# A GRU with routed experts on one core: what stands between the last time step and the first expert, and the preparation ahead of the steps

## The diff under test

The change does six things. The states are turned and the logits' shares added ahead of the branch on the flag, with the flag read in between; the loop, if taken, turns them again. The first W1 is loaded after step 24 into buffers that are free by then (`gi_full`, `carried`, `wb`), its peaks are found between the shares, and its low parts are made in 16 pieces inside waits of the search and after it. The turned rows go back into `hs` and are stored from there in pieces of 512 bytes, the probabilities in a store of their own in pieces of 16 bytes. The token list is made by groups: 128 columns of one-hot instead of 512, and 16 matmuls instead of 64. A gather has a semaphore for each group of 128 tokens. In the preparation all of x has one scale, found before the first gates are kept, and the split pieces of W_hh and of the gates are spread otherwise over the steps.

```diff
+        tokT = hx[:, NG * (ROW + D) + HID_RING * CAP: ...]
+        def rows(n):
+            return hs[:, :, 2 * n + 1:2 * n + 3, :].rearrange("p (b k) l c -> p b k (l c)", b=2)
+        slots = gi_full[:, 0:2, :]...
+        first_w1 = ((3, 0, gi_full[...]), (3, GI_RING * GCOLS, carried[...])) + tuple(
+            (c, 0, wb[:, c * H:(c + 1) * H]) for c in range(3))
-        WHH_AT = {5: (0, 1), 6: (2, 3), 7: (4, 5), 8: (6, 7), 13: (8, 9), 14: (10,), 15: (11,)}
+        WHH_AT = dict(zip((0, 1, 5, 6, 7, 8, 13, 14, 15, 16, 17, 18), range(WHH_PIECES)))
 # SyncE
+            for n in range(1, NC_ - 1):
+                sp.dma_start(xT[:, n, :, :], ...)          # all of x ahead of W_hh
...
+            sp.wait_ge(S["gi_kept"], 12 * NC_)
+            sp.wait_ge(S["gi_low"], 8 * NC_)
+            sp.wait_ge(S["zh_done"], KD * FIRST)
+            for n, (c, start, dst) in enumerate(first_w1):
+                sp.dma_start(dst, w_src[W1][0, :, c, start:start + dst.shape[1]]).then_inc(S["first_w1_loaded"][n], 16)
             sp.wait_ge(S["gru_over"], 1)
-            load(W1, 0, 0)
+            for k in range(KD):
+                for v in range(2):
+                    sp.dma_start(rows_dst[v, :, :, k * P:(k + 1) * P],
+                                 hs[v * COLS:(v + 1) * COLS, k, 1:L + 1, :].rearrange("p (n l) c -> p n (l c)", l=2)
+                                 ).then_inc(S["rows_stored"], 16)
             sp.wait_ge(S["probs_in"], 1)
-            for n in range(0, NT, ROWS_B):
-                sp.wait_ge(S["rows_copied"], n + ROWS_B)
-                for v in range(2):
-                    sp.dma_start(rows_dst[v, :, n:n + ROWS_B], rows[v * COLS:(v + 1) * COLS, n:n + ROWS_B, :])
+            for v in range(2):
+                sp.dma_start(rows_dst[v, :, :, D:ROW], prob[v * COLS:(v + 1) * COLS, :, :]).then_inc(S["probs_stored"], 16)
             load(W2, 0, 1)                                 # here without a wait for the stage buffer
 # TensorE
+            pe.wait_ge(S["rn_done"], STEPS_F + STEPS_ROUND + KD)
+            for n in range(3):
+                turn_states(n, 0)
             any_apart(1)
             pe.wait_ge(S["flag_ready"], 1)
+            for n in range(3, NT):
+                turn_states(n, 0)
             more = pe.value_load(flag[0:1, 0:1])
...
-                    for g in range(NG):
-                        mm = pe.matmul(ps[:, 6, g:g + 1], slots[:, n, g * P:(g + 1) * P], tok_id[:, n:n + 1], ...)
+                    mm = pe.matmul(ps[:, 6, 0:NG], slots[:, n, :], tok_group[:, bass.ds(e, 1), n, :]..., ...)
             def turn_tokens(e):
-                pe.wait_ge(S["gathered"], 16 * NG * e + 16 * NG)
                 for g in range(NG):
+                    pe.wait_ge(S["gathered"][g], 16 * e + 16)
 # GpSimd, ahead of the branch
+            pool.partition_all_reduce(peak_all[:, BIAS:BIAS + 1], peak[:, BIAS:BIAS + 1], P, RMAX).then_inc(S["peak_known"], 1)
 # VectorE
+            PEAKS_AT = {2: 0, 5: 2, 8: 3, 11: 4, 13: 1}
             check(0)
-            dve.sem_inc(S["flag_ready"], 1)
+            for n in range(NT):
+                share(n, 0)
+                if n == 1:
+                    read_flag(0)
+                    dve.sem_inc(S["flag_ready"], 1)
+                if n in PEAKS_AT:
+                    first_peak(PEAKS_AT[n])
...
-            chunk_max(W1, 3, 0)
-            whole_max(W1, 0)
             dve.wait_ge(S["exp_done"], 1)
-            set_scale(W1, 0)
-            w1_scales(0)
...
-            with dve.Fori(0, CHUNKS) as c:
-                for u in range(2):
-                    search(2 * c + u, c)                   # 1,024 columns of W1's low part in each of 8 passes
-            for i in range(2 * CHUNKS, SEARCH_PASSES):
-                search(i, None)
+            EARLY = SEARCH_PASSES - 4
+            search(0, lambda: set_scale(W1, 0))
+            search(1, lambda: w1_scales(0))
+            search(2, lambda: None)
+            search(3, lambda: None)
+            for i in range(EARLY):
+                search(4 + i, lambda: first_low(i))        # 512 columns each
...
+            make_groups()
             one_hot(0, range(NT))
             make_idx(0)
-            find_peak(W2, 1)
+            for i in range(EARLY + 4, len(FIRST_PIECES)):
+                first_low(i)                               # 6 pieces of 16
+            for c in range(CHUNKS):
+                chunk_max(W2, c, 1)
+            whole_max(W2, 1)
             tokens_low(0)
```

More of the change, by code:

```diff
@@ L81, in gru_moe @@
         hid = big[:, 2 * WM:3 * WM].bitcast(F16).rearrange("p (i k c) -> p i k c", i=2, k=KH)
-        later = [WM]
+        later = [2 * WM]
         def take(n):
@@ L190, in gru_moe @@
         pos = sb("pos", [P, E, NT])
-        slot_no = sb("slot_no", [P, CAP], F16)
+        slot_no = sb("slot_no", [P, P], F16)
+        group_no = sb("group_no", [P, NG])
+        pos_in = sb("pos_in", [P, E, NT])
+        group = sb("group", [P, E, NT])
+        in_group = sb("in_group", [P, E, NT, NG], F16)
+        tok_group = sb("tok_group", [P, E, NT, NG], F16)
         tok_id = sb("tok_id", [P, NT], F16)
@@ L302, in _ @@
         def _(sp):
-            for k in range(KD):
-                sp.dma_start(x_first[:, k, :], x_t[:, CHUNK_ORDER[0], k, :]).then_inc(S["first_loaded"][k], 16)
-                sp.dma_start(wih_sb[:, k, 0:D], wih_src[:, k, 0:D]).then_inc(S["first_loaded"][k], 16)
+            for k in range(2):
+                sp.dma_start(x_first[:, 2 * k:2 * k + 2, :], x_t[:, CHUNK_ORDER[0], 2 * k:2 * k + 2, :]
+                             ).then_inc(S["first_loaded"][k], 16)
             for g in range(1, 3):
@@ L322, in load @@
                 for c in range(CHUNKS):
-                    if not (isinstance(fetched, int) and fetched == 0):
+                    if not (isinstance(fetched, int) and fetched == 1):
                         sp.wait_ge(S["w_low"], 2 * CHUNKS * fetched + (2 * c + 2 - 2 * CHUNKS))
@@ L475, in any_apart, with states_of, turn_states @@
                 pe.wait_ge(S["worst_ready"], count)
-                pe.matmul(ps[0:1, 4, 0:1], worst[:, 2:3], ones[:, 0:1], start=True, stop=True).then_inc(S["worst_mm"], 1)
+                pe.matmul(ps[0:1, 7, 511:512], worst[:, 2:3], ones[:, 0:1], start=True, stop=True).then_inc(S["worst_mm"], 1)
+            def states_of(n, k):
+                return hs[:, k, 2 * n + 1:2 * n + 3, :].rearrange("p l c -> p (l c)")
+            def turn_states(n, before):
+                if n >= 4 or before:
+                    pe.wait_ge(S["rows_copied"], before + max(n - 3, 0))
+                    pe.wait_ge(S["shares_added"], before + max(n - 3, 0))
+                for k in range(KD):
+                    mm = pe.matmul(turn_ps[:, n % 4, k // 2, k % 2, :], states_of(n, k), turn[:, k, :], start=True, stop=True)
+                mm.then_inc(S["turned"], 1)
+            pe.wait_ge(S["turn_ready"], KD + 1)
+            pe.wait_ge(S["rn_done"], STEPS_F + STEPS_ROUND + KD)
+            for n in range(3):
+                turn_states(n, 0)
             any_apart(1)
             pe.wait_ge(S["flag_ready"], 1)
+            for n in range(3, NT):
+                if n == NT - 1:
+                    pe.wait_ge(S["state_done"], STEPS_F + STEPS_ROUND - KD * (ROUGH - 1))
+                turn_states(n, 0)
             pe.sem_inc(S["pe_waited"], 1)
@@ L490, in _ @@
                         any_apart(r + 2)
[L492 to L507, removed]
+                pe.wait_ge(S["again"], 1)
+                for n in range(NT):
+                    turn_states(n, NT)
             with pe.Fori(0, SEARCH_PASSES) as i:
@@ L581, in expert @@
                         turn_tokens(e + 1)
+            pe.wait_ge(S["group_made"], 1)
             token_list(0)
@@ L591, in _ @@
         def _(act):
+            for k in range(2):
+                act.dma_start(wih_sb[:, 2 * k:2 * k + 2, 0:D], wih_src[:, 2 * k:2 * k + 2, 0:D]
+                              ).then_inc(S["first_loaded"][k], 16)
             act.dma_start(bih[:, :], b_ih).then_inc(S["small_loaded"], 16)
@@ L651, in _ @@
                 first_tile(m)
+                first_high(m)
             for k in range(KD):
                 wih_high(k)
-            act.wait_ge(S["x_loaded"][1], 16)
             for k in range(KD):
                 x_high(0, k)
-            first_tile(3)
-            first_tile(4)
+            for m in range(3, ACT_HIGHS):
+                first_tile(m)
+                first_high(m)
             act.wait_ge(S["gates_known"], 1)
[L660 to L667, removed]
+            for k in range(KD):
+                whh_high(k)
+            for m in range(ACT_HIGHS, 12):
                 first_tile(m)
@@ L700, in run, with copy_rows @@
                         step(steps + 8 * i + 4 * u)
+            def copy_rows(n):
+                act.copy(rows(n), turn_ps[:, n % 4, :, :, 0:P]).then_inc(S["rows_copied"], 1)
+            for n in range(NT):
+                act.wait_ge(S["turned"], n + 1)
```

(112 more changed lines are left out.)

183 lines of the change are left out of this document (92 added, 91 removed).

## The program it belongs to

```python
def cell(h, x):                                    # GRU, T=128 steps in the cell's own setup, here x is (4, 512, 512)
    gi, gh = x @ W_ih + b_ih, h @ W_hh + b_hh
    i_r, i_z, i_n = jnp.split(gi, 3, axis=-1)
    h_r, h_z, h_n = jnp.split(gh, 3, axis=-1)
    r, z = jax.nn.sigmoid(i_r + h_r), jax.nn.sigmoid(i_z + h_z)
    n = jnp.tanh(i_n + r * h_n)
    return (1.0 - z) * n + z * h

hs = scan(cell, cond_2048, x)                      # 2048 tokens of 512
logits = hs @ Wg + bg                              # 4 experts, the best two of each token
probs = softmax(where(top2, logits, -inf))
for i in range(4):                                 # capacity 512 tokens an expert
    sel_p, sel_idx = top_k(where(assigned_i, probs[:, i], -inf), 512)
    y = gelu(hs[sel_idx] @ W1[i]) @ W2[i] * sel_p  # 512 -> 2048 -> 512
    out = out.at[sel_idx].add(y)
return x + out
```

## Baseline

| | us |
|---|---|
| median of 3 runs (900.26 to 902.24) | 902.24 |
| the profiled execution's own time | 901.38 |
| its span in the profile | 899.6 |
| the steps end, the check starts | 458.8 |
| first product of the first expert starts | 548.0 |
| the end of the span | 899.6 |
| the 8 stores of state rows (516 KB each, pieces of 2,064 bytes), issued over | 13.0 |
| first W1 loaded from 463.5 on, first W2 from 510.9 on | |

### One profiled run, no edit

The page is one execution under the profiler, slowest core; times in us unless marked ns, Lnnn a source line. Parts: engine busy times, 40 slices in busy tenths (PEclk is TensorE's granted clock), DMA queues, the critical chain, the costliest instruction groups (busy, mean ns, idle before and its releaser), DMA issues.

```text
span 899.6 us, 28130 instructions
## 1 busy us (share of the span) xinstructions
PE 808.9 (90%) x11698; PEld 531.5 (59%) x11699; DVE 634.0 (70%) x2083; ACT 414.9 (46%) x852; POOL 181.9 (20%) x458
## 2 busy tenths in 40 slices
PE   7979899997999999999954147999999999999996
PEld 3436565687999899999944134444444444444442
DVE  5968898876888888888855865767666765774500
ACT  0767575653545545455423304834373257406600
POOL 1012121222433334333310010022002101120011
PEclk9999999998999999999978557999999999999999
DMA  8800000000000000000031740437152706350011
GB/s 322 333 0 3 2 2 1 2 3 3 4 5 4 4 4 4 5 4 4 4 131 60 226 174 24 141 95 211 24 182 63 210 12 202 84 169 13 1 24 23
DMA packets 20646, 62.58 MB, mean 70 GB/s; under 512 B 2160, under 2 KB 2160, under 8 KB 18032
## 3 DMA queue, kind: packets, MB, share of 16 engines
q1 hardware_dynamic: 16224, 52.47, 17.0%
q0 software_dynamic: 3584, 8.42, 5.2%
q10 hardware_dynamic: 720, 0.03, 0.1%
HBM read 52.49 MB, written 12.62 MB: 72 GB/s over the span
## 4 chain that ended last, share of the span: by engine, by line
PE 70%; DVE 20%; issue 5%; ACT 2%; DMA 1%; POOL 1%; DVEq 0%; SPq 0%; POOLq 0%
PE ps L564 19%; PE ps L577 18%; PE ps L400 18%; PE ps L392 8%; DVE wa L1078 4%; DVE wa L1083 3%; DVE halves L1094 3%; ACT wa L673 2%; PE ps L410 2%; PE ps L506 2%; DVE ocand L1087 1%; PE ps L552 1%; PE ps L544 1%; DMA big<-in_w_ih 1%; DVE chunk_peak L1010 1%
## 5 line engine op out<-in xcount | busy, mean ns | idle before, releaser
L400 PE MATMUL ps<-halves,wa 128*128 128x64 f16 x8448 | 289.8, 194 | 7.6 <-DVE halves L1094 1.4
L400 PEld LDWEIGHTS ps<-halves,wa 128*128 128x128 f16 x8448 | 273.4, 98 | 34.9 <-DVE halves L1094 15.9
L564 PE MATMUL ps<-wb,big 128*128 128x512 f16 x768 | 168.8, 382 | 1.5 <-DVE wb L1382 1.5
L577 PE MATMUL ps<-big 128*128 128x512 f16 x768 | 166.9, 379 | 0.0
L673 ACT ACTIVATE wa<-ps,un_gates 128x128 f32<-128x128 f32 x288 | 100.2, 366 | 126.5 <-PE ps L400 120.1
L564 PEld LDWEIGHTS ps<-wb,big 128*128 128x128 f16 x768 | 75.2, 98 | 93.1 <-issue 4.4
L577 PEld LDWEIGHTS ps<-big 128*128 128x128 f16 x768 | 75.2, 98 | 89.9
L678 ACT ACTIVATE wa<-wa,un_gates 128x64 f32<-128x64 f32 x288 | 99.1, 344 | 57.9 <-DVE wa L1083 51.4
L1078 DVE SCALAR_TENSOR_TENSOR wa<-ps,bhn_s,wa 128x64 f32<-128x64 f32 x288 | 80.0, 278 | 63.9 <-ACT wa L673 63.7
L392 PE MATMUL ps<-hx,wb 128*128 128x512 f16 x432 | 108.5, 384 | 4.9 <-issue 4.9
L740 ACT ACTIVATE hx<-ps,un_hid_in 128x512 f32<-128x512 f32 x64 | 43.7, 683 | 114.3 <-PE ps L564 112.0
(11 more groups left out here) (180 smaller groups left out, 685.7 us busy)
## 6 DMA issues: line engine op xcount, KB each, us to landing
wa<-in_w SPq DMA_DIRECT2D x32, 1024.0 KB, 7.3
hs_rows<-big SPq DMA_DIRECT2D x8, 516.0 KB, 6.4
hx<-in_x_t SPq DMA_DIRECT2D x3, 1024.0 KB, 18.6
big<-in_w_hh SPq DMA_DIRECT2D x4, 768.0 KB, 15.1
big<-in_w_ih SPq DMA_DIRECT2D x2, 1024.0 KB, 10.1
wa<-in_x_t SPq DMA_DIRECT2D x4, 256.0 KB, 4.8
big<-in_w_ih SPq DMA_DIRECT2D x4, 256.0 KB, 7.0
hx<-hs_rows,idx POOLq DMA_INDIRECT x16
```

Of the source, the lines that this page charges most:

```text
L400: mm = pe.matmul(gate_ps[:, j, g, :], whh_parts[:, k, w, (4 * g + j) * P:(4 * g + j + 1) * P], halves[:, src, k, h, :], start=False, stop= ...
L564: mm = pe.matmul(ps[:, m % 2, :], w1p[:, w, k, m * P:(m + 1) * P], tokT[:, t, k, :], start=(k == 0 and n == 0), stop=(k == KD - 1 and n == 2))
L577: mm = pe.matmul(ps[:, 2 + g % 2, :], hid[:, h, k, g * P:(g + 1) * P], w2p[:, w, k, :], start=(k == 0 and n == 0), stop=(k == KH - 1 and n ...
```

## Expected

TensorE was taken to bound steps and experts, VectorE's serial chain the stretch between; 18 us there, 3.5 from later lists, 3 from preparation and 2 from rough steps sum to 26.5 us, so about 876 us, range 868 to 887.

## Timing with the edit

Change in run time: -3.2%.

The changed kernel takes 871.91 us (median of 4 runs, 871.78 to 873.14) against 901.73 us of the kernel before in the same comparison (median of 4). The ratio is 0.9675, with a 95% interval of 0.9658 to 0.9692. The profiled execution took 871.8 us, its span is 870.0 us.

A forecast was written before the change was run, and what follows sets the result against it.

The forecast's parts named there:

- Its main reason: Between steps and experts, 458.8 to 548.0 us, VectorE's serial chain bounds the kernel; the changes there give 18 us.
- The main cause: Ranking's end to probabilities, 486.1 to 496.2 us: W1's last peak and the all-reduce wait leave the path, 10 us less.
- The rough steps: In the rough steps, the reordered splits may return 2 of 8 us of TensorE's waits.
- Turning: Ahead of the branch, behind only the segment check and some 13 us of VectorE work: logits at 478, 5.4 us less.
- The ten passes and what precedes them: From 496.2 to 523.5 us: eight passes, stretched by 1.3 us of splitting, become bare ones of 2.1 us; 4.8 us less.
- The grouped list: Before the first expert: grouping adds four small operations and two of 0.4 us but shortens one-hot; about even.
- the three later ones: Later token lists, 1.6 us each in the chain, fall to about 0.4 us: 3.5 us less.
- The preparation: Before the first fill, TensorE's 4.8 us gap loses VectorE's late x peak (4.4 us), x_known no earlier: 3 us.
- The first product: Behind the list, VectorE's six late pieces (4 us) precede W2's four peaks and the tokens' low parts: 2 us more.
- The way to a slower time: If small pieces each cost a store what 2,064-byte ones did, 13 us become some 65: about 906 us; slower: chance 0.04.

## Afterwards

### Why the prediction was right in its sum, and where its terms were not

The prediction was 876 us, in a range of 868 to 887; measured were 871.91 us, 29.8 us less than before where 26.5 us were forecast. Its main reason held; two of its terms were mis-sized, in opposite directions, the steps giving 4.9 us more than forecast and the turning 2.6 us less, so that the sum comes closer than its terms partly by luck.

**The main cause.** Between the last step and the first expert a serial chain, most of it VectorE's, sets the time. The largest piece that the change takes out of it is W1's last peak (the largest magnitude, from which the scale of its float16 parts is set), GpSimd's all-reduce over the partitions and the scale, which stood between the ranking and the probabilities. The prediction took off 10 us for it. In the trace the stretch from the logits to the probabilities fell from 12.8 to 2.7 us, and with only this chain put back (and the early all-reduce taken out) the kernel took 882.44 us, 10.5 us more (880.93 to 886.14 in four runs), with 13.55 us in that stretch. Of these, some 6 us are one cost: GpSimd's first all-reduce after its hundreds of step operations starts that long after its peak is there. The kernel before with nothing added but an all-reduce of a long known peak, which GpSimd runs while the check is done, took 894.44 instead of 902.03 us. The two ways replace each other: with W1's peaks known early, leaving the early all-reduce out brings 873.05 us, 1.1 us more, as the scale is first read 9.8 us behind the peak.

**The rough steps: the term that was too small.** The prediction said that taking the splits of the gates (the casts to float16 and the low parts) ahead of a step's own work may return "2 of 8 us" of TensorE's waits. With the splits put back behind the step's own work, and all else as changed, the kernel took 880.73 us, 8.8 us more. TensorE's waits at the injections (the matmuls that add the gates' part from the input) of a new block of eight steps came back, 7.1 us (8.0 us before). Two of the three lie in the rough steps, the first 20, which use high parts only; the longest, 4.4 us, lies behind them, at step 24. Behind it TensorE's next 126 matmuls took 4.59 us where the same number takes some 3.8, and the granted clock of a stretch around that wait, between its levels of 1.2 and 2.4 GHz, was 0.77 in the kernel before and 1.00 in the changed one.

Not all of the 8.8 us is the order's. Behind a wait for issue of 1.9 us during W1's load, which both kernels have, 120 matmuls took 5.21 us with the splits put back and 3.66 us in the changed kernel; that is some 1.5 us of clock, which leaves the order some 7.3 us. The step that failed is the discount from 8 to 2 us: the waits stood on TensorE's own path, and hardly anything took their place. What did is small: in the step ahead of step 24 two splits now stand in front of the step's own work, and the injection and the first product of step 24 wait 0.4 and 0.7 us.

The whole stretch from the first fill (TensorE's product of the input with W_ih) to the check behind the last step fell by 6.9 us: the 7.3 us, 1.6 us of the fill itself (see the preparation, below) and 0.9 us that no run isolates, less the 2.9 us of waits for issue during W1's load, which are new.

**Turning: the term that was too large.** The prediction said 5.4 us sooner from the check to the logits; the trace has 2.8 (24.6 to 21.8 us). Its "some 13 us" of VectorE's work on the logits' shares and W1's peaks took 14.4 us (452.2 to 466.6), with VectorE twice waiting over 1 us for a turned tile, and the jump over the longer loop cost 3.3 us of issue against 1.5 before. Part of the first is TensorE's clock: with the early all-reduce left out, the 104 matmuls of the turning behind the flag ran at a granted clock of 1.00 instead of 0.88 and took 11.97 us instead of 13.64, VectorE's two waits were 0.16 and 0.72 us instead of 1.19 and 1.36, and the stretch took 20.5 us. TensorE had been idle for the same 1.82 us ahead of them in both; what decides on the clock there is open. With turning back behind the branch the changed kernel took 877.10 us, 5.2 us more; that is not the same quantity, since W1's peaks then run behind the branch as well and the small copies follow the turning instead of preceding it.

**Terms that held.** The ten passes and what precedes them fell by 5.1 us (forecast 4.8): a bare pass takes 2.07 us and 512 columns of splitting fit into its wait. The grouped list cost 0.3 us before the first expert ("about even") and gave 3.6 us in the three later ones, 1.58 to 0.38 us each (forecast 3.5). The preparation gave 2.8 us (forecast 3), and 1.6 us more behind it that the prediction did not count: after 1.0 instead of 4.9 us of idle time the first 37 matmuls of the fill took 8.20 us instead of 9.83, at a granted clock of 1.00 instead of 0.83. The first product started 1.8 us later behind the list (forecast 2), and for the reason given: with W2's four peaks moved behind the tokens' low parts the kernel took 868.42 us, and the first product started 12.2 us behind the list instead of 15.9.

**The way to a slower time.** It supposed that pieces of 512 and 16 bytes cost a store what 2,064-byte pieces did. The eight stores of 512-byte pieces were issued over 14.4 us, against 13.0 us before with a quarter of the pieces; from the first issue to the last landing they took 21.8 us against 18.2. The two stores of probabilities landed some 12 us ahead of the list, so the gather never waited for them.

### What to carry to other kernels

Look at what stands between two operations of the engine that sets the time, not at what is long: the peak and scale of a weight that does not depend on the data can be found any time earlier, and a service engine's cost for its first special operation can be paid while it has nothing to do. When an engine of the critical path waits for a conversion, start from the whole wait as the gain of doing the conversion ahead of the producer's own work, and take off only what a row shows to end close behind; here 7.1 us of waits were worth some 7.3 us, with the lower clock behind them. A fill-in moved into a wait has to be checked against what then comes last: here W2's peaks, ahead of the tokens' low parts on VectorE, cost 3.5 us at the start of the experts.

### What the runs showed of the hardware

- GpSimd's first all-reduce after a long run of element-wise operations starts 5.8 to 6.8 us late, although the same operation had run at about 26 and 36 us: 5.83 to 6.03 us behind the last step's operation in the five traces with an early one, and 6.1, 6.2 and 6.8 us behind its peak in the three traces in which W1's is the first. In these three the cost was paid once the awaited peak was there, not while the engine waited for it; the later ones start within 0.6 us of their peaks. The Trainium skill, GPSIMD Engine Reference, 2.1 Instruction dispatch, puts the first call to a freshly loaded kernel at approximately 6 us, with no instruction of its own in the profile; the traces agree in size. That the code was loaded again is an inference: the profile records no DMA packet on any queue in these 6 us (448.35 to 454.28 us in the changed kernel, 488.63 to 494.71 in the one before). Whether the element-wise operations bring the cost or the more than 400 us since the last all-reduce, no run separates.
- A jump over a loop that is not taken cost VectorE 1.5 us before and 3.3 us after, and TensorE 3.6 us before. The Trainium skill, Runtime: NRT & Kernel Launch, Instruction fetch mechanics, says that a taken branch out of the prefetched window has to fetch its target first. The traces fit that: the profile's instruction queues carry no packet in VectorE's 1.5 us (462.06 to 463.56), two in its 3.3 us (466.61 to 469.94) and three in TensorE's 3.6 us (463.50 to 467.05). That the longer body made the difference, no run isolates.
- While 4 MB of W1 are loaded during the steps (281 to 296 us, 283 GB/s), TensorE waits twice for issue, 0.99 and 1.93 us. All six kernels that load W1 there have two such waits; the two that load it behind the steps, the kernel before and the same with an early all-reduce, have none in the steps. In the kernel before, an instruction queue (q8) brings 13 packets of 16 KB from 240 to 300 us, one in 4.6 us; in the changed kernel it brings none from 278.5 to 285.5 and none from 286.7 to 292.0 us, and each wait ends behind the packet that follows. So TensorE seems to run out of instructions during the load; no run took the load out with all else kept, so the cause stays open.
- Behind that second wait of 1.93 us the granted clock stayed at 2.4 GHz in the changed kernel (3.66 us for 120 matmuls) and fell with the early all-reduce left out (0.68 over the stretch, so partly at 1.2 GHz; 5.21 us). A difference of 1.5 us between two kernels can be this alone.
